# Retention stage of a decoder: an inverse square root moved to GpSimd, part of the low halves moved to VectorE

## The chip, the cores and the metric

One core of one Trainium2 chip runs the whole program. Its engines are TensorE (PE for the matmuls, PEld for the loading of stationary data), VectorE (DVE), ScalarE (ACT), GpSimd (POOL) and SyncE (SP, which issues most of the transfers). Each engine works through its own list of instructions in the order of that list; semaphores tie the lists together. The metric is the device time of one execution in microseconds (us), as the median of several executions. A unit below is always one piece of 128 x 512 scores.

## The reference

The input is `x` of shape (32, 128, 256), 32 sequences of 128 tokens, and a context of the same shape. Two decoder layers run in six stages: softmax attention, retention on the context, a routed SwiGLU mixture of experts, a Lie rotation with a codebook, attention with one key head, and a mixture of experts with SiLU. The change lies in the second stage alone. Per head `h` of 16 with 16 features, for a sequence `b`, the stage computes this:

```
xn    = layernorm(x[b])
q, k  = xpos(xn Wq), xpos_down(ctx[b] Wk)          # rotated by position
v     = ctx[b] Wv
o[h]  = (q k^T * decay mask of head h) v           # no softmax
o[h]  = (o[h] - mean(o[h])) / sqrt(var(o[h]) + eps)   # over the 16 features of each token and head
x[b] += (silu(xn Wg) * o) Wo
```

What matters for the change is the fifth line: for each token and head a variance of 16 features, and one over its square root.

## The kernel before, in words

`decoder` runs the six stages one after the other. `retention` (lines 1090 to 1676) works on 8 groups (`NG`) of 4 sequences. A group has 16 units (`UNITS`); a unit is 4 heads of one sequence, so its scores are a tile of 128 x 512. Eight units make a half of two sequences, counted by `m` (0 to 15), and the output of a half is one PSUM bank `pO` of 128 x 512; there are two such banks.

The order of the work is written out by hand as a software pipeline. Every engine runs the same counter `t` (`each_step`, from -48 to 167), and at each `t` it does what is due: `unit(t, lag)` gives the unit that is `t - lag`; `due(t, at)` gives group `g` when `t = at + 16 g`; `pair(t, first, second)` gives half `m = 2g` at `first + 16 g` and `m = 2g + 1` at `second + 16 g`. What stands first in `step` comes first on that engine. The steps of one unit `n`:

- step n, PE `score` writes `pS[n % 2]`; DVE `mask` (line 1399) multiplies it by the causal mask and writes `sim[n % 4]` in float32;
- step n+1, ACT `sim_high` (line 1541) writes `simh`, the float16 high half; POOL `low` (line 1637) writes `siml = sim - simh`, the float16 low half;
- step n+4, PE `retain` (line 1329) multiplies `simh` and `siml` with the values into `pO[m % 2]`.

`mask(n)` waits until `low(n - 4)` is done, since there are 4 `sim` buffers (`SIMS`), and `retain(n)` waits for `low(n)`. The function `by_dve` decides which engine does `low(n)`: DVE where `n % 16` is in `DVE_LOW`, which is empty, so POOL does all 128. The code of `low` on DVE (line 1405) exists already and runs at step n+2.

The normalisation of a half `m` (steps taken modulo 16, for the first half of a group, then for the second): ACT `square` at 14 and 6; DVE `vary` at 15 and 7 (a reduction, line 1410, and a multiply-add, line 1412, which writes `var`, 128 x 32); ACT `deviate` at 0 and 8 (a square root, line 1552, which needs another function table than SiLU); DVE `invert` at 0 and 8 (a reciprocal, line 1417); POOL `scale` at 1 and 9 (line 1645: gate times `inv`, 128 x 512); DVE `gated` at 3 and 11 (line 1423: `pO` times gate). The first `retain` of half m+2, PE's at step 4 or 12, waits for `gated(m)`, since it writes the same bank.

The other work on POOL in a group: `power_of_var` (line 1615, the layer norm's rstd as a power of -0.5, 128 x 4), `context_low` (1619), `add_turned` twice (1626, two instructions each), `low_part` twice (1632). `power` is a tile of 128 x 64 filled with -0.5 at the start. DVE takes the layer norm's statistics in `RowStats.combine` (lines 84 to 93) at step 8. The next groups' projections run beside the units of this group: their steps begin 48 before the group's own.

## Time and profile before

| | us |
|---|---|
| median of 3 runs | 1955.33 |
| lowest and highest | 1949.84, 1955.81 |
| the profiled execution, its time | 1949.84 |
| the profiled execution, its span | 1948.1 |
| busy in the span: PE, DVE, ACT, POOL | 1317.0, 1126.1, 713.2, 679.5 |
| retention's units, from the first mask to the last | 292.6 to 541.2 |
| retention's tail after them, to its last addition into X | 541.6 to 568.7 |

The span is what the hardware profiler recorded from the first instruction to the last; the execution's own time is 1.7 us more. Over the whole span no engine is busy even 70%, but that average runs over six stages with different limits. Only the stretch between 236 and 570 us belongs to retention, and only that stretch has to be read for this change. A row of a group of instructions gives the line, the engine, the operation, output and inputs with their shapes, the count, then busy time, mean ns of one, and the engine's idle time just ahead of them with what ended it.

### The profile page before, as it was taken

The page shows a single profiled execution, that of the slowest core. Times are in us where ns is not written, and L with a number is a line of the kernel's source. Part 1 is how long each engine was busy: PE and PEld are TensorE (multiplying, and loading weights), DVE is VectorE, ACT ScalarE, POOL GpSimd, SP SyncE. Part 2 cuts the span into 40 slices and gives each one's busy share as a digit, 9 for nine tenths or more (in the row PEclk, how much of TensorE's full clock was granted, in tenths as well). Part 3 has the DMA queues.
Part 4 walks back from the last instruction along what each step waited for, and adds up shares of the span by engine and source line. Part 5 has one row for each costly group of instructions (what it writes and reads, how often), then busy time and mean ns, then how long its engine had stood idle before and what let it go on. Part 6 is the DMA issues. An engine that isn't in the chain of part 4 may idle for free. (4 is left out here: it accounts for less than half of the span.)

```text
span 1948.1 us, 34577 instructions
## 1 busy us (share of the span) xinstructions
PE 1317.0 (68%) x12171; PEld 1017.7 (52%) x12172; DVE 1126.1 (58%) x2095; ACT 713.2 (37%) x1206; POOL 679.5 (35%) x599
## 2 busy tenths in 40 slices
PE   3777567788743003999999435784478883379997
PEld 2555335666633002999999335642356552246665
DVE  4777548777647531555555465348477764754444
ACT  2222335665511221444444111023266673223343
POOL 1111159998831483000000374006177795000000
PEclk9787788878765555999999755555787885579999
DMA  7200366455300461222211521003733310000000
GB/s 276 67 0 0 69 116 121 76 99 87 45 1 1 172 207 68 66 65 65 65 60 58 175 87 43 2 0 63 143 83 60 67 30 1 1 1 22 22 22 22
DMA packets 109788, 127.92 MB, mean 66 GB/s; under 512 B 11508, under 2 KB 97910, under 8 KB 107256
## 3 DMA queue, kind: packets, MB, share of 16 engines
q1 hardware_dynamic: 103544, 109.78, 23.8%
q0 software_dynamic: 6144, 16.79, 2.6%
q8 instruction: 65, 1.06, 0.2%
q14 instruction: 35, 0.29, 0.0%
HBM read 72.89 MB, written 45.61 MB: 61 GB/s over the span
## 5 line engine op out<-in xcount | busy, mean ns | idle before, releaser
L2598 POOL TENSOR_TENSOR q_pl<-q_ex,q_ph 128x512 f16<-128x512 f32 x128 | 147.0, 1162 | 40.5 <-ACT q_ph L2552 40.1
L1803 POOL DMA_INDIRECT l_XN<-slot_results,slot x32 | 32.6, 1019 | 353.0 <-POOLq L47 344.2
L1637 POOL TENSOR_TENSOR r_siml<-r_sim,r_simh 128x512 f16<-128x512 f32 x128 | 146.2, 1160 | 19.3 <-ACT r_simh L1541 19.0
L2401 DVE TENSOR_REDUCE q_mx<-q_pS 128x4 f32<-128x512 f32 x128 | 86.7, 685 | 74.4 <-PE q_pS L2329 73.7
L1399 DVE TENSOR_TENSOR r_sim<-r_pS,r_causal 128x512 f32<-128x512 f32 x128 | 86.6, 682 | 57.2 <-PE r_pS L1313 53.8
L966 PE MATMUL mt_pU<-mt_xh,mw_w 128*128 128x256 f16 x624 | 116.2, 274 | 1.5 <-DVE mt_xl L1054 1.5
L966 PE MATMUL mt_pV<-mt_xh,mw_w 128*128 128x256 f16 x624 | 116.2, 274 | 0.0
L1541 ACT ACTIVATE r_simh<-r_sim 128x512 f16<-128x512 f32 x128 | 80.0, 628 | 84.4 <-DVE r_sim L1399 81.5
L977 PE MATMUL mt_pY<-mw_w,mt_hh 128*128 x624 | 106.4, 273 | 1.0 <-DVE mt_hl L1068 1.0
L953 PE MATMUL mt_turn<-ident,mt_xin 128*128 128x128 f32 x156 | 24.0, 277 | 118.8 <-DMA mt_xin<-slot_rows 118.8
L2820 DVE TENSOR_TENSOR s_hc<-s_h,s_pC 128x512 f32<-128x512 f32 x64 | 44.0, 688 | 101.9 <-ACT s_h L2789 101.9
L2759 PE MATMUL s_pU<-s_XH,s_w 128*128 (+1 forms) x288 | 99.1, 386 | 2.6 <-PEq L2662 2.6
L2748 PE MATMUL s_pY<-s_w,s_hh 128*128 128x256 f16 x576 | 99.5, 273 | 0.7 <-DVE s_hl L2803 0.7
L2546 ACT ACTIVATE q_ex<-q_pE 128x512 f32<-128x512 f32 x128 | 76.6, 599 | 63.6 <-PE q_pE L2350 40.0
L761 POOL DMA_INDIRECT slot_rows<-mw_rows,slot x64 | 79.3, 1239 | 55.8 <-PEq L751 36.6
L2789 ACT ACTIVATE s_h<-s_pU,s_b 128x512 f32<-128x512 f32 x72 | 49.5, 688 | 127.1 <-PE s_pU L2759 127.1
L1022 ACT ACTIVATE mt_hh<-ahead 128x512 f16<-128x512 f32 x78 | 49.2, 630 | 121.0 <-DVE ahead L1063 121.0
L1060 DVE TENSOR_TENSOR ahead<-mt_pU,ahead 128x512 f32<-128x512 f32 x78 | 54.0, 692 | 68.2 <-ACT ahead L1016 68.2
L966 PE MATMUL mt_pU<-mt_xl,mw_w 128*128 128x256 f16 x312 | 85.6, 274 | 0.0
L966 PE MATMUL mt_pV<-mt_xl,mw_w 128*128 128x256 f16 x312 | 85.6, 274 | 0.0
L1068 DVE TENSOR_TENSOR mt_hl<-ahead,mt_hh 128x512 f16<-128x512 f32 x78 | 54.0, 693 | 54.3 <-ACT mt_hh L1022 54.3
L977 PE MATMUL mt_pY<-mw_w,mt_hl 128*128 x312 | 85.0, 273 | 0.0
(491 smaller groups left out, 4139.5 us busy)
## 6 DMA issues: line engine op xcount, KB each, us to landing
ahead<-in_L_ffn_W SPq DMA_DIRECT2D x12, 1024.0 KB, 5.1
slot_rows<-zeros SPq DMA_DIRECT2D x3, 3328.0 KB, 21.7
mt_xin<-slot_rows SPq DMA_DIRECT2D x39, 256.0 KB, 2.8
slot_results<-mt_yout SPq DMA_DIRECT2D x39, 256.0 KB, 2.2
r_kstack<-k_bounce SPq DMA_DIRECT2D x48, 128.0 KB, 4.8
r_qstack<-q_bounce SPq DMA_DIRECT2D x48, 128.0 KB, 6.1
q_Q<-m_bounce SPq DMA_DIRECT2D x24, 256.0 KB, 6.3
X<-in_x SPq DMA_DIRECT2D x4, 1024.0 KB
```

The lines of the kernel that those rows point to most:

```text
L761: pool.indirect_dma_start(rows[:, :], bass.IndirectOffsetOnAxis(ap=slot[:, k, b:b + 1], axis=0), rowsN[:, b, :], None).then_inc(scattered, 16)
L966: last = pe.matmul(ps[half][:, j, :], W[x][:, e, dc, cols], (xh, xl)[y][p][:, dc, :], start=(m == 0), stop=(m == len(steps) - 1))
L977: last = pe.matmul(pY[:, a, :], (hh, hl)[x][half][:, j, a * P:(a + 1) * P], W3[y][:, e, half * HALF + j, :], start=half == 0 and j == 0 an ...
L1060: dve.tensor_tensor(t_[half][:, :, :], pU[half][:, :, :], sg[half][:, :, :], ALU.mult).then_inc(t_done, 1)
L1399: dve.tensor_tensor(sim[n % SIMS][:, :].rearrange("p (h t) -> p h t", t=S), pS[n % 2][:, :].rearrange("p (h t) -> p h t", t=S), repeat(tab ...
L1541: act.activation(simh[n % RING][:, :], sim[n % SIMS][:, :], ACT.Copy).then_inc(s["simh"], 1)
L1637: pool.tensor_tensor(siml[n % RING][:, :], sim[n % SIMS][:, :], simh[n % RING][:, :], ALU.subtract)\
L2401: dve.tensor_reduce(mx[:, at:at + UNIT], pS[n % 2][:, :, :], AX, ALU.max).then_inc(s["taken"], 1)
L2546: act.activation(ex[n % 3][:, :], pE[n % 2][:, :], ACT.Exp, scale=ATT).then_inc(s["exp"], 1)
L2598: pool.tensor_tensor(pl[n % RING][:, :], ex[n % 3][:, :], ph[n % RING][:, :], ALU.subtract)\
L2748: last = pe.matmul(pY[:, b, :], (hh, hl)[x][j % RING][:, b * S:(b + 1) * S], W2[y][:, j, :], start=False, stop=False, skip_group_check=True)
L2759: last = pe.matmul(pU[j % RING][:, :], W1[x][:, j, dc, :], (XH, XL)[y][:, dc, bass.ds(g * GT, GT)], start=(n == 0), stop=(n == len(steps) ...
```

## The change

In `retention` two things change. First, ACT's `deviate` and DVE's `invert` go, with the tile `dev` and its semaphore; POOL gets an `invert` of its own, which waits for `var` and raises it to the power -0.5 in one instruction of 128 x 32, at the same steps 0 and 8, after POOL's other work of that step and ahead of `scale`. Second, `DVE_LOW` becomes (1, 4, 7, 10, 13), so of the 16 `low` of each group five run on DVE (steps 3, 6, 9, 12 and 15) and eleven stay on POOL. No transfer and no matmul is touched.

```diff
--- before.py
+++ after.py
@@ -1102,7 +1102,7 @@
     GATES = 4
     LAG = 4
     FIRST, LAST = -3, NG + 2
-    DVE_LOW = ()
+    DVE_LOW = (1, 4, 7, 10, 13)
     with ExitStack() as scope:
         c = Core(nc, scope, sems, "r_")
         names = "QKgVo"
@@ -1116,7 +1116,7 @@
             "weights_high weights_low v_summed v_centred tables_in bias_in bias_high bias_low made "
             "rstd shifted xn turned xh xl ctx_in ctx_h ctx_l k_projected k_cos k_sin k_added kh kl "
             "q_projected q_cos q_sin q_added qh ql gate_projected gate v_projected vh vl scored masked simh low_dve low_pool "
-            "retained squared var_sum var deviated inverted scaled gated gated_turned gh gl out_projected x_done").split()}
+            "retained squared var_sum var inverted scaled gated gated_turned gh gl out_projected x_done").split()}
         cleared = [c.sem(f"cleared{i}") for i in range(HALVES)]
         stored = {n: [c.sem(f"{n}_stored{i}") for i in range(2)] for n in "qk"}
         loaded = {n: [c.sem(f"{n}_loaded{i}") for i in range(HALVES)] for n in "qk"}
@@ -1142,7 +1142,7 @@
         sim = [c.sb(f"sim{i}", [P, UNIT * S]) for i in range(SIMS)]
         simh, siml = ([c.sb(f"{n}{i}", [P, UNIT * S], f16) for i in range(RING)] for n in ("simh", "siml"))
         sq = ahead.area[:, spare + DC * GT:spare + DC * GT + 2 * D].rearrange("p (h e) -> p h e", e=HD)
-        varsum, var, dev, inv = (c.sb(n, [P, 2, 2 * NH]) for n in ("varsum", "var", "dev", "inv"))
+        varsum, var, inv = (c.sb(n, [P, 2, 2 * NH]) for n in ("varsum", "var", "inv"))
         gh, gl = (c.sb(n, [P, DC, GT], f16) for n in ("gh", "gl"))
         pA4 = pA[:, :, :].rearrange("p a (b t) -> p (a b) t", t=D)
         pB4 = pB[:, :, :].rearrange("p a (b t) -> p (a b) t", t=D)
@@ -1411,10 +1411,6 @@
                     dve.wait_ge(s["var_sum"], m + 1)
                     dve.tensor_scalar(var[:, m % 2, :], varsum[:, m % 2, :], 1.0 / HD, LN_EPS * RET * RET, ALU.mult, ALU.add)\
                        .then_inc(s["var"], 1)
-
-                def invert(m):
-                    dve.wait_ge(s["deviated"], m + 1)
-                    dve.reciprocal(inv[:, m % 2, :], dev[:, m % 2, :]).then_inc(s["inverted"], 1)
 
                 def gated(m):
                     g, hf = m // 2, m % 2
@@ -1463,9 +1459,6 @@
                     m = pair(t, 15, 23)
                     if m is not None:
                         vary(m)
-                    m = pair(t, 16, 24)
-                    if m is not None:
-                        invert(m)
                     m = pair(t, 19, 27)
                     if m is not None:
                         gated(m)
@@ -1546,10 +1539,6 @@
                         act.wait_ge(s["var_sum"], m)
                     act.activation(sq[:, :, :], pO[m % 2][:, :].rearrange("p (h e) -> p h e", e=HD), ACT.Square)\
                        .then_inc(s["squared"], 1)
-
-                def deviate(m):
-                    act.wait_ge(s["var"], m + 1)
-                    act.activation(dev[:, m % 2, :], var[:, m % 2, :], ACT.Sqrt).then_inc(s["deviated"], 1)
 
                 def gated_high(g):
                     act.wait_ge(s["gated_turned"], DC * (g + 1))
@@ -1586,9 +1575,6 @@
                     m = pair(t, 14, 22)
                     if m is not None:
                         square(m)
-                    m = pair(t, 16, 24)
-                    if m is not None:
-                        deviate(m)
                     g = due(t, 34)
                     if g is not None:
                         gated_high(g)
@@ -1636,6 +1622,11 @@
                     pool.wait_ge(s["simh"], n + 1)
                     pool.tensor_tensor(siml[n % RING][:, :], sim[n % SIMS][:, :], simh[n % RING][:, :], ALU.subtract)\
                         .then_inc(s["low_pool"], 1)
+
+                def invert(m):
+                    pool.wait_ge(s["var"], m + 1)
+                    pool.tensor_tensor(inv[:, m % 2, :], var[:, m % 2, :], power[:, 0:2 * NH], ALU.pow)\
+                        .then_inc(s["inverted"], 1)
 
                 def scale(m):
                     g, hf = m // 2, m % 2
@@ -1666,6 +1657,9 @@
                     g = due(t, -17)
                     if g is not None:
                         low_part("q", g)
+                    m = pair(t, 16, 24)
+                    if m is not None:
+                        invert(m)
                     m = pair(t, 17, 25)
                     if m is not None:
                         scale(m)
```

POOL before, from step 0 to step 9 of a group (`r_kturned<-r_kturned,ahead` is `add_turned`, `r_siml` is `low`, `r_gate<-r_gate,r_inv` is `scale`, `r_rstd` the layer norm's power):

```order
L1626 TENSOR_TENSOR r_kturned<-r_kturned,ahead 128x512 x2
L1637 TENSOR_TENSOR r_siml<-r_sim,r_simh 128x512
L1645 TENSOR_TENSOR r_gate<-r_gate,r_inv 128x512
L1637 TENSOR_TENSOR r_siml<-r_sim,r_simh 128x512 x3
L1632 TENSOR_TENSOR r_ksplit<-r_kturned,r_ksplit 128x1024
L1637 TENSOR_TENSOR r_siml<-r_sim,r_simh 128x512 x4
L1615 TENSOR_TENSOR r_rstd<-r_rs_ve,power 128x4
L1637 TENSOR_TENSOR r_siml<-r_sim,r_simh 128x512
L1645 TENSOR_TENSOR r_gate<-r_gate,r_inv 128x512
```

POOL after, the same place:

```order
L1612 TENSOR_TENSOR r_kturned<-r_kturned,ahead 128x512 x2
L1628 TENSOR_TENSOR r_inv<-r_var,power 128x32
L1623 TENSOR_TENSOR r_siml<-r_sim,r_simh 128x512
L1636 TENSOR_TENSOR r_gate<-r_gate,r_inv 128x512
L1623 TENSOR_TENSOR r_siml<-r_sim,r_simh 128x512 x2
L1618 TENSOR_TENSOR r_ksplit<-r_kturned,r_ksplit 128x1024
L1623 TENSOR_TENSOR r_siml<-r_sim,r_simh 128x512 x2
L1628 TENSOR_TENSOR r_inv<-r_var,power 128x32
L1601 TENSOR_TENSOR r_rstd<-r_rs_ve,power 128x4
L1623 TENSOR_TENSOR r_siml<-r_sim,r_simh 128x512
L1636 TENSOR_TENSOR r_gate<-r_gate,r_inv 128x512
```

The power of 128 x 32 stands ahead of each half's `scale`, once behind `r_kturned` and once ahead of `r_rstd`; the runs of `low` are shorter.

DVE before, from the first half's `vary` on (`r_sim<-r_pS,r_causal` is `mask`, `r_gate<-r_pO,r_gate` is `gated`):

```order
L1410 TENSOR_REDUCE r_varsum<-ahead 128x32
L1412 TENSOR_SCALAR r_var<-r_varsum 128x32
L1399 TENSOR_TENSOR r_sim<-r_pS,r_causal 128x512
L79 BN_STATS r_rs_stat<-X 128x6
L1417 RECIPROCAL r_inv<-r_dev 128x32
L1399 TENSOR_TENSOR r_sim<-r_pS,r_causal 128x512
L79 BN_STATS r_rs_stat<-X 128x6
L1399 TENSOR_TENSOR r_sim<-r_pS,r_causal 128x512
L79 BN_STATS r_rs_stat<-X 128x6
L1399 TENSOR_TENSOR r_sim<-r_pS,r_causal 128x512
L1423 TENSOR_TENSOR r_gate<-r_pO,r_gate 128x512
```

DVE after, the same place:

```order
L1410 TENSOR_REDUCE r_varsum<-ahead 128x32
L1412 TENSOR_SCALAR r_var<-r_varsum 128x32
L1399 TENSOR_TENSOR r_sim<-r_pS,r_causal 128x512
L79 BN_STATS r_rs_stat<-X 128x6
L1399 TENSOR_TENSOR r_sim<-r_pS,r_causal 128x512
L79 BN_STATS r_rs_stat<-X 128x6
L1399 TENSOR_TENSOR r_sim<-r_pS,r_causal 128x512
L79 BN_STATS r_rs_stat<-X 128x6
L1399 TENSOR_TENSOR r_sim<-r_pS,r_causal 128x512
L1405 TENSOR_TENSOR r_siml<-r_sim,r_simh 128x512
L1419 TENSOR_TENSOR r_gate<-r_pO,r_gate 128x512
```

The reciprocal is gone, and a `low` stands between a `mask` and `gated`.

ACT before, from the second half's square on:

```order
L1547 ACTIVATE ahead<-r_pO 128x512
L1541 ACTIVATE r_simh<-r_sim 128x512 x2
L1503 ACTIVATE r_ch<-r_ctx 128x1024
L1552 ACTIVATE r_dev<-r_var 128x32
L1541 ACTIVATE r_simh<-r_sim 128x512 x3
L1535 ACT_TABLE_LOAD
L1535 ACTIVATE r_gate<-r_pA 128x1024
L1541 ACTIVATE r_simh<-r_sim 128x512
```

ACT after, the same place:

```order
L1540 ACTIVATE ahead<-r_pO 128x512
L1534 ACTIVATE r_simh<-r_sim 128x512 x2
L1496 ACTIVATE r_ch<-r_ctx 128x1024
L1534 ACTIVATE r_simh<-r_sim 128x512 x3
L1528 ACTIVATE r_gate<-r_pA 128x1024
L1534 ACTIVATE r_simh<-r_sim 128x512
```

The square root and the table load ahead of the gate's SiLU are gone, as is the load ahead of the first half's square root.

## Rows read from the trace of the kernel before

**Rows 1.** Retention in stretches of 1, 4, 1 and 2 groups; columns in the first line.

```profile
core 0: us, PE busy (x) PEld busy (x) DVE busy (x) ACT busy (x) POOL busy (x), PEclk, DMA share, GB/s
292.50:324.50 32.00, 23.72 (x316) 18.11 (x316) 23.87 (x37) 19.06 (x28) 30.15 (x25) 0.88 0.55 100
324.50:464.50 140.00, 113.10 (x1476) 90.42 (x1476) 106.01 (x175) 87.51 (x131) 129.01 (x105) 0.83 0.55 92
464.50:494.10 29.60, 25.62 (x364) 21.57 (x364) 21.21 (x31) 18.47 (x28) 26.00 (x23) 0.84 0.61 90
494.10:541.60 47.50, 33.01 (x544) 27.88 (x544) 31.66 (x51) 24.14 (x42) 39.55 (x36) 0.72 0.33 46
```

**Rows 2.** Instruction groups of POOL in 358.2 to 393.2 us.

```profile
L1637 POOL TENSOR_TENSOR r_siml<-r_sim,r_simh 128x512 f16<-128x512 f32 x17 | 19.6, 1162 | 1.8 <-ACT r_simh L1541 1.8
...
L1615 POOL TENSOR_TENSOR r_rstd<-r_rs_ve,power 128x4 f32<-128x4 f32 x1 | 1.0, 1020 | 0.9 <-DVE r_rs_ve L93 0.9
```

**Rows 3.** Waits of the whole retention stage: total us, times, longest.

```profile
ACT r_simh L1541 <- DVE r_sim L1399: 81.5, 81, 3.2
...
POOL r_siml L1637 <- ACT r_simh L1541: 19.0, 23, 2.3
...
DVE r_gate L1423 <- POOL r_gate L1645: 11.9, 11, 2.6
PE r_pO L1329 <- DVE r_gate L1423: 10.8, 9, 2.0
```

**Rows 4.** POOL groups by shape, whole kernel: the powers and a small addition.

```profile
L1615 POOL TENSOR_TENSOR r_rstd<-r_rs_ve,power 128x4 f32<-128x4 f32 x8 | 8.1, 1018 | 31.3 <-DVE r_rs_ve L93 31.3
...
L2097 POOL TENSOR_TENSOR ly_me<-ly_ss,ly_eps 128x4 f32<-128x4 f32 x8 | 2.3, 285 | 9.3 <-ACT ly_sq L2086 8.9
...
L1930 POOL TENSOR_TENSOR lo_vn<-lo_vss,lo_half 32x1 f32<-32x1 f32 x1 | 0.5, 540 | 2.0 <-DVE lo_css L1952 2.0
L1931 POOL TENSOR_TENSOR lo_cn<-lo_css,lo_half 64x1 f32<-64x1 f32 x1 | 0.5, 540 | 0.0
```

**Rows 5.** The instructions on `r_var`: duration min/median/max.

```profile
L1412 DVE TENSOR_SCALAR r_var<-r_varsum x16: 181/850/4477, 323.5 to 555.5; 128x32 f32<-128x32 f32 x16
```

**Rows 6.** Timeline of POOL, 333 to 341 us: start, length, instruction.

```profile
334.58 4.50 POOL L1637 TENSOR_TENSOR r_siml<-r_sim,r_simh 128x512 f16<-128x512 f32 x4
```

**Rows 7.** Timeline of DVE, same stretch.

```profile
334.64 4.48 DVE L1412 TENSOR_SCALAR r_var<-r_varsum 128x32 f32<-128x32 f32 x1
```

**Rows 8.** Timeline of POOL, 303 to 308 us.

```profile
301.86 4.50 POOL L1637 TENSOR_TENSOR r_siml<-r_sim,r_simh 128x512 f16<-128x512 f32 x4
```

**Rows 9.** Timeline of DVE, same stretch.

```profile
304.08 1.19 DVE L85 TENSOR_TENSOR r_rs_both<-r_rs_stat 128x4 f32<-128x4 f32 x1
305.19 1.19 DVE L86 TENSOR_TENSOR r_rs_dev<-r_rs_stat 128x4 f32<-128x4 f32 x1
```

**Rows 10.** A subtraction of one unit's size on DVE, in another stage.

```profile
L2803 DVE TENSOR_TENSOR s_hl<-s_hc,s_hh x72: 684/685/693, 1727.6 to 1936.6; 128x512 f16<-128x512 f32 x72
```

**Rows 11.** Instruction groups of ACT in the retention stage.

```profile
L1552 ACT ACT_TABLE_LOAD x6 | 7.7, 1283 | 0.1
L1535 ACT ACT_TABLE_LOAD x5 | 6.4, 1283 | 0.1
```

**Rows 12.** Timeline of POOL in the tail.

```profile
538.79 6.75 POOL L1637 TENSOR_TENSOR r_siml<-r_sim,r_simh 128x512 f16<-128x512 f32 x6
545.49 1.07 POOL L1645 TENSOR_TENSOR r_gate<-r_gate,r_inv 128x512 f32<-128x512 f32 x1
556.36 1.06 POOL L1645 TENSOR_TENSOR r_gate<-r_gate,r_inv 128x512 f32<-128x512 f32 x1 [9.81 <-DVE r_inv L1417]
```

**Rows 13.** Timeline of DVE in the tail.

```profile
542.49 0.85 DVE L1412 TENSOR_SCALAR r_var<-r_varsum 128x32 f32<-128x32 f32 x1
...
546.59 0.69 DVE L1423 TENSOR_TENSOR r_gate<-r_pO,r_gate 128x512 f32<-128x512 f32 x1 [2.59 <-POOL r_gate L1645]
...
555.45 0.18 DVE L1412 TENSOR_SCALAR r_var<-r_varsum 128x32 f32<-128x32 f32 x1
```

## The prediction

> **What bounds the kernel now.** Shares over the whole span say nothing of one stage, so I read first the busy time of each engine by stretch, retention alone [rows 1]. In the four groups with full work POOL is busy 129.0 of 140.0 us, 92%; DVE 106.0, PE 113.1, ACT 87.5. In the lighter groups of the last row POOL is still the densest, 39.6 of 47.5. Second, the groups on POOL [rows 2]: a `low` costs 1162 ns, 16 of them are over half of a group's 32, and POOL's idle time is 1.8 us waiting for a high half and 0.9 for the layer norm. Third, the waits of the stage [rows 3]. ACT's 81.5 us on DVE is slack: POOL, which takes what ACT makes, waits only 19.0 us for it; and the chain square, `var`, `scale`, `gated` shows twice, DVE 11.9 us for `scale` and PE 10.8 us for `gated`. So POOL sets the pace and this chain is only just covered. Time put on POOL is paid in full; time put into the chain is paid once its cover is gone.
>
> **Taken from ACT and DVE.** ACT loses 11 table loads of 1283 ns, 14.1 us, and 16 square roots [rows 11]; DVE loses 16 reciprocals. All of it is busy time of engines at 63% and 76% in the full groups [rows 1], and the idle time of ACT ahead of its high halves is 81.5 us [rows 3]. I count it as 0; what a load in a bad place may have cost POOL is bounded by POOL's 19.0 us of waits for ACT. The round trip DVE, ACT, DVE leaves the chain, which I count with the power.
>
> **Taken from POOL.** Of each 16 `low`, five go: 40 x 1.16 = 46 us over the stage, 5.8 per group.
>
> **The new power, 128 x 32, on POOL.** The trace has no such shape. It has the same operation at one column, 540 ns, and at four, 1018 ns [rows 4]; a plain addition of four columns takes 285. So it isn't flat: (1018 - 540) / 3 = 159 ns a column. A straight line gives 540 + 31 x 159 = 5.5 us. The bounds: no column after the fourth costs anything, 1.0 us; eight times the row of four, 8.1 us. In between, the excess over the addition shared by column, 285 + 32 x 183, gives 6.1. The two rows of one column have 32 and 64 partitions and the same 540 ns, so partitions don't matter and columns do. I take 5.5, as nothing shows the line bending. Sixteen of them are 88 us, about twice what POOL gives away.
>
> The Trainium skill (GPSIMD Engine Reference, § 3.1 Elementwise — side-by-side cycle accounting) counts about 2.6 cycles an element for an operation with two inputs; by that, an estimate for 28 more columns at the 1.2 GHz that its § 1 gives is 0.06 us, and the power would stay near 1.1 us. The 512-column `low` follows this rule, the step from one column to four does not; what the rule would make of the time is the first rival.
>
> **The `low` on DVE.** Alone, a subtraction of this shape takes 0.69 us there [rows 10]. But it reads two tiles in SBUF, beside a busy POOL. Two kinds of rows show what such neighbours do to each other. The two tiny additions of `RowStats.combine` (two inputs in SBUF, 0.16 us where POOL is quiet) took 1.19 us each, and the starts and ends match POOL's run of four `low` [rows 8, 9]: each waited for one of POOL's instructions to end. `vary`'s multiply-add of 128 x 32 took between 0.18 and 4.48 us [rows 5], and the 4.48 are exactly POOL's run of four [rows 6, 7]. I conclude that a `low` on DVE and an instruction on POOL don't overlap: POOL gives away 1.16 us and loses 0.69 back. The Trainium skill (SBUF — State Buffer, § Who interferes with whom) states it so: the two share one port pair, and an operation of DVE with two SBUF inputs and a GpSimd operation that reads SBUF exclude each other for a whole instruction. The trace agrees with 1.19 against 0.16 us. Bounds per `low`: 0 (full overlap) to 1.16 (DVE waits out one more of POOL's instructions, and its `mask`, queued behind, comes late enough to starve POOL for as long). I take 0.69.
>
> **The sum, by stretches of [rows 1].**
> - First group: no half is due for its power yet. POOL and DVE's `low` together 30.2 - 5.8 + 3.5 = 27.9 us against 32.0; PE and DVE, at 24, then set more of the pace, so I take 30: -2.
> - Four full groups: 129.0 - 20 x 1.16 + 8 x 5.5 + 20 x 0.69 = 163.6 us, and 4 for waits that remain (11.0 now; more work on POOL covers part): 167.6 against 140.0, +28. PE, DVE and ACT stay below this.
> - The next: 26.0 - 5.8 + 11.0 + 3.5 = 34.7, and 3 of waits: 37.7 against 29.6, +8.
> - The last two: 39.6 - 11.6 + 22.0 + 6.9 = 56.9, and 3: 60 against 47.5, +12. Here it's the chain more than the load. From `var` to `gated` stand the power, a `low` of 1.2, `scale` of 1.1 and `gated` of 0.7, some 8.4 us, for which the schedule leaves 4 steps, 6 us at 1.5 us a step. DVE stops at `gated` with the next masks behind it, and PE at the next `retain`.
> - The tail, nothing beside it. For the half before the last, `var` ends at 543.3, `scale` starts only at 545.5 behind six `low` [rows 12, 13]; with fewer of them the power may start near 543.5, ends at 549.0, `gated` starts near 550.1 instead of 546.6: +3.5. The last half's `var` ends at 555.6 and its `scale` starts at 556.4; now 5.5 us after: +4.7. Together +8.
>
> Sum: -2 + 28 + 8 + 12 + 8 = +54. The profiled execution took 1949.8 us, so 2004. It was the fastest of three; the median stands 5.5 higher. I name 2005. One microsecond more or less of the power is 16 us.
>
> **Rivals.**
> 1. The power stays near what four columns cost, 1.0 to 1.2 us. For it: much of an instruction on POOL can be fixed cost. Against it: 540 to 1018 ns for three columns. Then POOL and the `low` of DVE make 129.0 - 23.2 + 8.8 + 13.8 = 128.4 in the full groups, as now, but the round trip and the table loads have gone; in the first group -2, in the last two 39.6 - 11.6 + 4.4 + 6.9 = 39.3, as now. What can be won is a part of the 10.8 us for which PE waits for `gated`, and of POOL's 19.0: about 8 us, 1942. This rival ends on the other side; it decides below a power of 5.5 - 54 / 16 = 2.1 us.
> 2. The `low` on DVE overlaps with POOL after all, the rows of 1.19 us being something that only tiny instructions suffer. Then 35 `low` of the powered groups cost nothing, -24 us: 1980.
> 3. The power is dearer than the line (6.1 to 8.1 us: +10 to +42), or the blocked DVE holds up `mask` so that POOL starves. For it: the 4.48 us for which DVE let a run of POOL pass; a power ahead of `combine` at step 8 does the same with the next `mask` queued behind. 2015 to 2045, 2028 as its middle.
> 4. POOL's relief and the power cancel (a power near 2.1 us): 1950.
> 5. The power costs 2.5 to 4 us: 1957 to 1980.
>
> **How the numbers follow.** The forecast 0.45, with its own range 1990 to 2020; rival 1 0.09, rival 2 0.15, rival 3 0.20, rival 4 0.03, rival 5 0.08. A difference under 0.3%, some 6 us, can't be told from no change here. Faster is rival 1, 0.09; same is rival 4, 0.03; slower the rest, 0.88. The range leaves out rivals 1 and 4, the cheap half of 5 and the far end of 3: 1972 to 2040.
>
> **What would show it.** In the profile of the changed kernel: a group `r_inv<-r_var,power` x16 with a mean near 5.5 us (1.1: rival 1; over 6: rival 3). No `r_dev`, and no table load on lines of the gate. `r_siml` on DVE x40: a mean clearly over 0.69 us, at times several us, means exclusion; a mean of 0.69, with POOL's at 1.16, is rival 2. DVE's wait for `r_gate` well above 11.9 us, PE's for `gated` above 10.8. The four full groups in about 168 us instead of 140.0, POOL's own busy time near 150. From the last mask to the stage's last addition 8 us more. The forecast is wrong in kind if POOL isn't the densest engine afterwards, or if the stage is no longer than 277 us.

## The result, and the profile after

| | before | after |
|---|---|---|
| median, us | 1955.57 | 2030.52 |
| lowest to highest (4 runs each) | 1949.84 to 1956.74 | 2026.6 to 2033.78 |
| ratio, 95% interval | | 1.0389 (1.0362 to 1.0416) |

The change costs 75 us. In the profiled executions the last addition of the retention stage ends at 568.7 us before and at 646.5 after, which is 77.8 of the 82.4 us between these two executions (2032.2 us, span 2030.2, against 1949.8, the lowest of the kernel before). So the loss lies in this stage.

The stage by stretches, after: the first group, four full groups, the next, the last two, the tail (columns in the first line; answers to [rows 1]):

```profile
core 0: us, PE busy (x) PEld busy (x) DVE busy (x) ACT busy (x) POOL busy (x), PEclk, DMA share, GB/s
293.40:325.20 31.80, 24.19 (x316) 18.29 (x316) 27.70 (x42) 17.70 (x27) 27.75 (x21) 0.82 0.65 111
325.20:504.10 178.90, 119.59 (x1476) 93.44 (x1476) 122.48 (x187) 76.48 (x115) 153.66 (x93) 0.77 0.44 72
504.10:539.80 35.70, 25.56 (x354) 21.48 (x355) 24.46 (x34) 16.18 (x24) 30.73 (x19) 0.83 0.44 66
539.80:608.60 68.80, 35.89 (x573) 30.08 (x570) 37.08 (x57) 22.13 (x37) 52.55 (x31) 0.62 0.23 32
608.60:645.00 36.40, 16.24 (x108) 11.92 (x107) 7.37 (x11) 3.45 (x5) 15.30 (x6) 0.59 0.00 0
```

| stretch | before | forecast | after |
|---|---|---|---|
| first group | 32.0 | 30 | 31.8 |
| four full groups | 140.0 | 168 | 178.9 |
| the next | 29.6 | 38 | 35.7 |
| last two | 47.5 | 60 | 68.8 |
| tail, to the last addition (568.7 and 646.5) | 27.1 | 35 | 37.9 |

GpSimd is busy 153.7 us in the full groups, near the forecast of 150. But the stretch took 178.9, so it stood idle for 25 us, more than twice the 11.0 of before, while its load was said to set the pace. The power and VectorE's low halves (least, median and most of their durations, in ns; the first has no row before, its neighbours are in [rows 4]; the second answers to [rows 10]):

```profile
L1628 POOL TENSOR_TENSOR r_inv<-r_var,power x16: 5417/5426/5443, 326.5 to 627.5; 128x32 f32<-128x32 f32 x16
```

```profile
L1405 DVE TENSOR_TENSOR r_siml<-r_sim,r_simh x40: 679/682/2372, 296.9 to 608.5; 128x512 f16<-128x512 f32 x40
```

The power is 5426 ns. The waits of the stage after (to be read against [rows 3]; total us, times, longest):

```profile
ACT r_simh L1534 <- DVE r_sim L1399: 162.7, 85, 8.6
DVE r_gate L1419 <- POOL r_gate L1636: 58.3, 12, 7.6
...
PE r_pO L1329 <- DVE r_gate L1419: 50.6, 10, 7.4
POOL r_siml L1623 <- ACT r_simh L1534: 40.4, 19, 4.8
```

VectorE's wait for `scale` has grown from 11.9 to 58.3 us, TensorE's for `gated` from 10.8 to 50.6, ScalarE's for `mask` from 81.5 to 162.7, and GpSimd too waits twice as long for high halves, 40.4 us instead of 19.0. That last wait isn't the power's: it is 21.3 us with the power alone (e1 below) and 49.8 with VectorE's low halves alone (e2). What the stop at `gated` looks like in one half, GpSimd first, from the power of a half on (start, length, then the idle time ahead in brackets):

```profile
413.75 5.43 POOL L1628 TENSOR_TENSOR r_inv<-r_var,power 128x32 f32<-128x32 f32 x1
419.16 1.14 POOL L1623 TENSOR_TENSOR r_siml<-r_sim,r_simh 128x512 f16<-128x512 f32 x1
420.27 1.05 POOL L1636 TENSOR_TENSOR r_gate<-r_gate,r_inv 128x512 f32<-128x512 f32 x1
421.28 2.26 POOL L1623 TENSOR_TENSOR r_siml<-r_sim,r_simh 128x512 f16<-128x512 f32 x2
423.50 2.12 POOL L1618 TENSOR_TENSOR r_ksplit<-r_kturned,r_ksplit 128x1024 f16<-128x1024 f32 x1
428.25 1.16 POOL L1623 TENSOR_TENSOR r_siml<-r_sim,r_simh 128x512 f16<-128x512 f32 x1 [2.62 <-ACT r_simh L1534]
```

VectorE in the same stretch:

```profile
415.58 0.69 DVE L1399 TENSOR_TENSOR r_sim<-r_pS,r_causal 128x512 f32<-128x512 f32 x1 [0.20 <-PE r_pS L1313]
416.19 0.68 DVE L1405 TENSOR_TENSOR r_siml<-r_sim,r_simh 128x512 f16<-128x512 f32 x1
421.35 0.69 DVE L1419 TENSOR_TENSOR r_gate<-r_pO,r_gate 128x512 f32<-128x512 f32 x1 [4.48 <-POOL r_gate L1636]
421.96 1.22 DVE L1423 TENSOR_TENSOR r_gl<-r_pB,r_gh 128x1024 f16<-128x1024 f32 x1
423.09 0.68 DVE L1399 TENSOR_TENSOR r_sim<-r_pS,r_causal 128x512 f32<-128x512 f32 x1
...
426.81 0.69 DVE L1399 TENSOR_TENSOR r_sim<-r_pS,r_causal 128x512 f32<-128x512 f32 x1 [2.71 <-PE r_pS L1313]
```

TensorE in the same stretch:

```profile
416.59 0.63 PE L1313 MATMUL r_pS<-r_qstack,r_kstack 128*128 128x128 f16 x4
422.19 0.20 PE L1329 MATMUL r_pO<-r_v,r_simh 128*128 128x16 f16 x2 [4.97 <-DVE r_gate L1419]
...
425.98 0.42 PE L1349 MATMUL r_pB<-r_wo,r_gl 128*128 128x256 f16 x1
426.19 0.58 PE L1313 MATMUL r_pS<-r_qstack,r_kstack 128*128 128x128 f16 x4
```

VectorE has made its masks until 416.3, then its low half, and then stands at `gated` for 4.48 us, since the power, a `low` and `scale` are in front of it. In that time TensorE, whose next `retain` waits for the same `gated`, makes no scores. When `gated` is done at 422.0, VectorE has one score left to mask, and waits 2.71 us for the next; GpSimd, with the power long behind it, is idle for 2.62 us at 428.25. That second wait is not a price of the stop: TensorE first works through the output projection that stands ahead of the score, and the kernel before has the same wait in the same place:

```profile
397.96 0.69 DVE L1423 TENSOR_TENSOR r_gate<-r_pO,r_gate 128x512 f32<-128x512 f32 x1 [0.92 <-POOL r_gate L1645]
...
403.47 0.69 DVE L1399 TENSOR_TENSOR r_sim<-r_pS,r_causal 128x512 f32<-128x512 f32 x1 [2.76 <-PE r_pS L1313]
```

Over the whole stage VectorE waits 53.8 us for scores before and 52.9 after. What differs between the two places is the stop at `gated`, 4.48 us against 0.92. TensorE's own speed suffers as well: for the same matmuls of the four full groups its granted clock is 0.77 instead of 0.83 of full speed, and its busy time 119.6 us instead of 113.1 [rows 1]. What that adds to the time was not measured by itself.

### The profile page after: what moved, and what is told of

It is laid out like the page before. It is cut to its first block and busy times, and to the rows that moved or that the text cites. A ratio compares the mean times of both kernels' runs of the same rounds, so it can differ in the third digit from the quotient of the medians.

```text
span 2030.2 us, 34550 instructions
## 1 busy us (share of the span) xinstructions
PE 1330.6 (66%) x12171; PEld 1024.4 (50%) x12172; DVE 1156.5 (57%) x2119; ACT 695.9 (34%) x1179; POOL 729.3 (36%) x575
## 5 line engine op out<-in xcount | busy, mean ns | idle before, releaser
L2592 POOL TENSOR_TENSOR q_pl<-q_ex,q_ph 128x512 f16<-128x512 f32 x128 | 146.9, 1161 | 44.3 <-ACT q_ph L2546 43.7
L1797 POOL DMA_INDIRECT l_XN<-slot_results,slot x32 | 32.8, 1024 | 353.3 <-POOLq L47 344.6
L1534 ACT ACTIVATE r_simh<-r_sim 128x512 f16<-128x512 f32 x128 | 79.6, 627 | 173.4 <-DVE r_sim L1399 162.7
L1623 POOL TENSOR_TENSOR r_siml<-r_sim,r_simh 128x512 f16<-128x512 f32 x88 | 106.5, 1221 | 40.5 <-ACT r_simh L1534 40.4
L1399 DVE TENSOR_TENSOR r_sim<-r_pS,r_causal 128x512 f32<-128x512 f32 x128 | 86.5, 683 | 54.5 <-PE r_pS L1313 52.9
L953 PE MATMUL mt_turn<-ident,mt_xin 128*128 128x128 f32 x156 | 24.3, 280 | 119.6 <-DMA mt_xin<-slot_rows 119.6
L2540 ACT ACTIVATE q_ex<-q_pE 128x512 f32<-128x512 f32 x128 | 76.6, 598 | 67.3 <-PE q_pE L2344 44.2
L1329 PE MATMUL r_pO<-r_v,r_simh 128*128 128x16 f16 x1024 | 56.8, 173 | 64.2 <-DVE r_gate L1419 50.6
L1628 POOL TENSOR_TENSOR r_inv<-r_var,power 128x32 f32<-128x32 f32 x16 | 86.9, 5430 | 17.6 <-DVE r_var L1412 17.5
L2783 ACT ACTIVATE s_h<-s_pU,s_b 128x512 f32<-128x512 f32 x72 | 49.5, 687 | 127.2 <-PE s_pU L2753 127.2
L1329 PEld LDWEIGHTS r_pO<-r_v,r_simh 128*128 128x128 f16 x1024 | 51.9, 102 | 70.1 <-issue 52.7
```

The source lines that it names most:

```text
L1329: last = pe.matmul(pO[m % 2][:, b % 2 * D + h * HD:b % 2 * D + (h + 1) * HD], (simh, siml)[x][n % RING][:, j * S:(j + 1) * S], vs[y][g % K ...
L1399: dve.tensor_tensor(sim[n % SIMS][:, :].rearrange("p (h t) -> p h t", t=S), pS[n % 2][:, :].rearrange("p (h t) -> p h t", t=S), repeat(tab ...
L1534: act.activation(simh[n % RING][:, :], sim[n % SIMS][:, :], ACT.Copy).then_inc(s["simh"], 1)
L1623: pool.tensor_tensor(siml[n % RING][:, :], sim[n % SIMS][:, :], simh[n % RING][:, :], ALU.subtract)\
L1628: pool.tensor_tensor(inv[:, m % 2, :], var[:, m % 2, :], power[:, 0:2 * NH], ALU.pow)\
L2592: pool.tensor_tensor(pl[n % RING][:, :], ex[n % 3][:, :], ph[n % RING][:, :], ALU.subtract)\
```

## The experiments

Medians; each group of runs has the kernel before beside it, at 1954.2 to 1956.5 us.

| kernel | median, us | ratio to before, 95% interval | to before, us |
|---|---|---|---|
| the change | 2030.5 | 1.0389 (1.0362 to 1.0416) | +75 |
| e1: the power only | 2039.2 | 1.0417 (1.0400 to 1.0435) | +83 |
| e2: VectorE's low halves only | 1963.7 | 1.0037 (1.0021 to 1.0052) | +7 |
| e3: the change, a subtraction for the power | 1968.2 | 1.0055 (1.0038 to 1.0071) | +12 |
| e3b: the change, the power of 16 columns | 1991.6 | 1.0195 (1.0172 to 1.0218) | +37 |
| e4: the change, the power 2 steps earlier | 1995.8 | 1.0209 (1.0184 to 1.0234) | +39 |
| e5: the change, other low halves on VectorE | 2020.6 | 1.0334 (1.0314 to 1.0353) | +65 |
| e6: before, five low halves of each group made by nobody | 1948.9 | 0.9963 (0.9949 to 0.9977) | -6 |
| e7: before, the chain 2 steps earlier | 1961.8 | 1.0037 (1.0023 to 1.0051) | +7 |
| e10: e1, five low halves made by nobody | 2022.4 | 1.0357 (1.0313 to 1.0401) | +67 |
| e8: e4 with six low halves under the power | 1975.6 | 1.0117 (1.0075 to 1.0158) | +21 |
| e9: before, `retain` one step later | 1954.1 | 0.9998 (0.9979 to 1.0017) | -1 |
| e11: e8, `retain` one step later | 1975.1 | 1.0105 (1.0077 to 1.0132) | +21 |

Two theories stood against each other. L, the forecast's: GpSimd's load sets the pace, so each microsecond on it is paid. C: the chain from `var` to `gated` does, since VectorE and TensorE, each in its own order, stop behind it.

**e1, the power only.**

```diff
--- after
-    DVE_LOW = (1, 4, 7, 10, 13)
+    DVE_LOW = ()
```

> The power on GpSimd as in the changed kernel, all low halves on GpSimd as before (no low half on VectorE). Theory L (GpSimd's load sets the pace, and a low half on VectorE excludes GpSimd for its 0.69 us): GpSimd gets 40 x 1.16 = 46 us back and VectorE's 28 us go, so +18 over the changed kernel, about 2049. Theory C (the chain var, power, low, scale, gated sets the pace, since VectorE and TensorE stop behind gated): two low halves and the power stand in the chain in both kernels, GpSimd's extra 46 us fall partly into its 58 us of waits (17.5 for var, 40.4 for high halves), about 2035 to 2045, with VectorE's wait for scale near 58 us as in the changed kernel. A time below 2030 would say that the low halves on VectorE cost more than they give.

```profile
DVE r_gate L1419 <- POOL r_gate L1636: 74.1, 12, 8.7
...
POOL r_siml L1623 <- ACT r_simh L1534: 21.3, 22, 2.5
```

Measured 2039.2, where C had it; the 46 us that GpSimd has more than in the changed kernel cost 9 (8 by the last column). VectorE's wait for `scale` is 74.1 us, though, where C had it near 58.

**e2, the low halves only.**

```diff
--- before
-    DVE_LOW = ()
+    DVE_LOW = (1, 4, 7, 10, 13)
```

> The square root on ScalarE and the reciprocal on VectorE as before, five of sixteen low halves on VectorE as in the changed kernel. Theory L with exclusion: -46 + 28 = -18 us, about 1937. Theory of full overlap: -46 less what other engines then bound, about 1915 to 1925. Rival: VectorE's low halves stand behind GpSimd's runs for 1.2 to 2.4 us each and hold up the masks, so nothing is won, 1950 to 1960.

Measured 1963.7. Both versions of a gain are wrong, and the rival that named VectorE's masks is nearest, if 4 us too low. Half of the change that was to win 18 us loses 7. VectorE's 40 low halves take 44.4 us there instead of 40 x 0.69 = 28, so they do stand behind GpSimd's instructions.

**e3, a subtraction in the power's place.**

```diff
--- after
-                    pool.tensor_tensor(inv[:, m % 2, :], var[:, m % 2, :], power[:, 0:2 * NH], ALU.pow)\
+                    pool.tensor_tensor(inv[:, m % 2, :], power[:, 0:2 * NH], power[:, 0:2 * NH], ALU.subtract)\
```

> The changed kernel with a plain subtraction of 128 x 32 in the place of the power (the inverse deviation is then 0, so the stage's result is left out of the output), same steps, same waits. It takes the power's duration alone away, some 5.1 us of 5.4, sixteen times. By my sum (16 us for each us of the power) it is 82 us faster than the changed kernel: 1949. Theory C, in which each power also stops VectorE and TensorE and makes them start again: more than 82 us, 1925 to 1940, and VectorE's wait for scale falls from 58 us to under 12. If something else in the change costs time (low halves on VectorE), it stays above 1955.

```profile
L1628 POOL TENSOR_TENSOR r_inv<-power x16: 234/240/245, 330.6 to 574.3; 128x32 f32<-128x32 f32 x16
```

```profile
DVE r_gate L1419 <- POOL r_gate L1636: 6.6, 5, 2.4
```

Measured 1968.2: 5.2 us less, sixteen times, give back 62 us, 12 for each microsecond. That is less than L had (82) and less than C had (more than 82), so C in the form of "each microsecond and then some" falls too; e3b shows how. VectorE's wait for `scale` has fallen from 58.3 to 6.6 us, as C expected. The time stays above 1955, as the last sentence allowed, because of the low halves on VectorE (e2 has +7 alone). Against e2 it has neither table loads nor square roots nor reciprocals, and is still 4 us slower: taking those away, with even a cheap instruction and its wait on GpSimd in their place, wins nothing. What it would win with nothing in their place no run shows.

**e3b, the power on 16 columns.**

```diff
--- after
-                    pool.tensor_tensor(inv[:, m % 2, :], var[:, m % 2, :], power[:, 0:2 * NH], ALU.pow)\
+                    if m == 0:
+                        pool.memset(inv[:, :, :], 1.0).then_inc(s["cleaned"], 1)
+                        pool.wait_ge(s["cleaned"], 1)
+                    pool.tensor_tensor(inv[:, m % 2, 0:NH], var[:, m % 2, 0:NH], power[:, 0:NH], ALU.pow)\
```

> The changed kernel with the power on 16 of the 32 columns (the other 16 stay at 1, so that half of the inverse deviations are left out). The straight line through 540 ns at one column and 5426 ns at 32 gives 2.9 us for the power. The changed kernel against the one with a plain subtraction has cost 62 us for about 5.1 us of duration, 12 us for each us. If that slope is the same all the way, it is 2.5 x 12 = 31 us faster than the changed kernel: 2000. If a part of the power is covered by the four steps and only the rest is paid, the first half of its duration is cheap and the second dear: under 1995.

```profile
L1631 POOL TENSOR_TENSOR r_inv<-r_var,power x16: 2897/2902/2920, 327.7 to 592.0; 128x16 f32<-128x16 f32 x16
```

The three durations 0.24, 2.90 and 5.43 us give 1968.2, 1991.6 and 2030.5 us. The first 2.66 us of duration, sixteen times 42.6 us, cost 23.4 (0.55 of them); the next 2.52 us, 40.3 us, cost 38.9 (0.96). So a part of the first half is covered, and of the second nothing or nearly so. (The duration is as the straight line has it: 2.9 at 16 columns.)

**e4, the power 2 steps earlier.**

```diff
--- after
-                    m = pair(t, 15, 23)
+                    m = pair(t, 13, 21)
                     if m is not None:
                         vary(m)
...
-                    m = pair(t, 14, 22)
+                    m = pair(t, 12, 20)
                     if m is not None:
                         square(m)
...
-                    m = pair(t, 16, 24)
+                    m = pair(t, 14, 22)
                     if m is not None:
                         invert(m)
```

> The changed kernel with square, vary and the power each 2 steps earlier (12/20, 13/21, 14/22), scale and gated where they are. Same work on every engine. Theory L: the same, 2025 to 2035. Theory C: the chain from var to gated gets 2 steps more, about 4 us for each of 16 halves at most; the part of the 77 us that my sum didn't have (21 us) and more comes back, 1985 to 2010, VectorE's wait for scale under 30 us instead of 58.

```profile
PE r_pO L1329 <- DVE r_gate L1419: 27.4, 9, 4.0
...
DVE r_gate L1419 <- POOL r_gate L1636: 26.8, 11, 7.0
PE r_pO L1329 <- POOL r_siml L1623: 26.3, 18, 3.4
DVE r_sim L1399 <- POOL r_siml L1623: 23.9, 13, 3.0
```

Same instructions, same load on every engine, 35 us less: 1995.8. The two waits at the end of the chain have gone from 50.6 and 58.3 us to 27.4 and 26.8. L has no room for that; C has. But two other waits have come: at its new place the power holds up low halves on GpSimd, and VectorE's masks, which need a free `sim` buffer, wait 23.9 us for them instead of 1.0, TensorE 26.3 instead of 3.3. So the chain won more than the 35 us that are left.

**e5, VectorE's low halves under the power.**

```diff
--- after
-    DVE_LOW = (1, 4, 7, 10, 13)
+    DVE_LOW = (0, 1, 7, 8, 9)
```

> The changed kernel with another choice of the five units whose low half VectorE makes: 0, 1, 7, 8, 9 instead of 1, 4, 7, 10, 13. They fall into steps 2, 3, 9, 10, 11, where GpSimd has the power, and two of them (0 and 8) stood on GpSimd between the power and scale. Theory C (the stop at gated sets the pace): 1.16 us less in the chain of each half, -10 to -20 us, 2010 to 2020. Exclusion also under the power: VectorE's low halves would take up to 5 us each. No exclusion under the power (the changed kernel's trace shows 0.68 us there): all 40 between 0.68 and 0.75 us where they fall under it. Theory L: the load is the same, 2030.

```profile
L1405 DVE TENSOR_TENSOR r_siml<-r_sim,r_simh x40: 673/681/1442, 296.3 to 588.9; 128x512 f16<-128x512 f32 x40
```

10 us less, 2020.6, just outside the weak end of C (2010 to 2020). The longest low half on VectorE falls from 2372 to 1442 ns. Of these 40, 21 lie within a power and none of them takes over 0.68 us. In the table below VectorE has 9.4 us less busy time than in the changed kernel and 4.9 less at `gated`: the larger part is low halves that don't wait.

**e6, five low halves made by nobody** (`DROPPED` holds the units 1, 4, 7, 10, 13; TensorE multiplies what an earlier unit left in the buffer).

```diff
--- before
         def by_dve(n):
-            return n % UNITS in DVE_LOW
+            return n >= RING and n % UNITS in DROPPED
...
-                eng.wait_ge(s["low_dve"], lows_dve(n) + 1)
+                eng.wait_ge(s["simh"], n + 1)
```

> The kernel before without five of sixteen low halves (units 1, 4, 7, 10, 13 from the first ring on; their low half is left out and TensorE multiplies what an earlier unit left in the buffer). 39 x 1.16 = 45 us less on GpSimd, nothing more on VectorE. My first reading (GpSimd at 92% sets the pace): 1910 to 1925. Rival (the loop of mask, score and high half between VectorE, TensorE and ScalarE sets it, and GpSimd just fills it): 1945 to 1955, with GpSimd's waits for high halves rising from 19 us by over 30.

e6 between the same two times as the four full groups of before (its stage is shorter, so the stretch holds a little more work), columns as above:

```profile
324.50:464.50 140.00, 118.00 (x1518) 95.17 (x1517) 104.25 (x178) 90.50 (x136) 109.82 (x88) 0.80 0.57 96
```

```profile
POOL r_siml L1637 <- ACT r_simh L1541: 49.5, 24, 4.8
```

GpSimd's busy time in the same 140 us falls from 129.0 to 109.8, and the time of the kernel falls by 6 us, not by 45: GpSimd waits for high halves instead, 49.5 us where it was 19.0, as the rival on record had it. An engine that was busy 92% of the time was not what set the pace.

**e7, the kernel before with the chain 2 steps earlier** (as e4, `deviate` and `invert` at 14 and 22).

```diff
--- before
-                    m = pair(t, 15, 23)
+                    m = pair(t, 13, 21)
                     if m is not None:
                         vary(m)
-                    m = pair(t, 16, 24)
+                    m = pair(t, 14, 22)
                     if m is not None:
                         invert(m)
...
```

> The kernel before with square, vary, square root and reciprocal each 2 steps earlier. If the chain to gated costs something in the kernel before too (VectorE waits 11.9 us for scale, TensorE 10.8 for gated), up to 10 us faster: 1945. If these waits only stand in for others: the same, 1953 to 1958.

```profile
PE r_pO L1329 <- DVE r_gate L1423: 28.5, 9, 4.2
DVE r_gate L1423 <- POOL r_gate L1645: 27.6, 10, 4.1
```

7 us slower, which no theory had. TensorE waits 28.5 us for `gated` instead of 10.8, though the reciprocal comes earlier. VectorE's wait for `scale` grows by 15.7 us and its busy time falls by 7.6, as `var`'s multiply-add takes 4.9 us in all instead of 14.1. Why `scale` comes later against `gated` is open; it says that the place of these steps matters by itself, so that e4's 35 us are what the chain and this place make together.

**e10, the power with five low halves made by nobody** (e1 with e6's edit).

```diff
--- e1
-            return n % UNITS in DVE_LOW
+            return n >= RING and n % UNITS in DROPPED
...
-                eng.wait_ge(s["low_dve"], lows_dve(n) + 1)
+                eng.wait_ge(s["simh"], n + 1)
```

> The power on GpSimd as in the changed kernel, and the five low halves of each group made by nobody (left out from the first ring on, as in the kernel e6). Against the power alone (2039) GpSimd has 45 us less to do and VectorE nothing more. Theory C: GpSimd's load matters only where it stands in the chain or behind a late start: 10 to 25 us faster, 2015 to 2030, near the changed kernel's 2030. Theory L: 45 us faster, 1994.

Measured 2022.4, as C had it. With the power there GpSimd's load counts for more than without (17 of 45 us against 6), but still for under half. VectorE's wait for `scale` is 70.1 us there. The changed kernel, which has those low halves on VectorE, is 8 us slower.

**e8, e9, e11.** e8 puts e4 together with low halves on VectorE at the power's new place; e9 and e11 let TensorE ask one step later.

```diff
--- e4
-    DVE_LOW = (1, 4, 7, 10, 13)
+    DVE_LOW = (5, 6, 7, 13, 14, 15)
--- before (e9), e8 (e11)
-    LAG = 4
+    LAG = 5
```

> The changed kernel with square, vary and power 2 steps earlier (35 us faster alone) and VectorE's low halves under the power's new place, six of them now (units 5, 6, 7, 13, 14, 15). If the two gains add (-35 and -10), about 1985; if both shorten the same stop at gated, 1990 to 1996.

> The kernel before with TensorE's retain one step later (lag 5 instead of 4). The chain to gated and the low halves get a step of about 2 us more before TensorE asks for them (it waits 10.8 us for gated, 4.2 for low halves). If these waits are what holds the loop, 5 to 15 us faster, 1940 to 1950; if the loop of score, mask and the projections holds it, the same, 1950 to 1958.

> The kernel e8 (the chain 2 steps earlier, six low halves under the power; 1976) with TensorE's retain one step later (lag 5). TensorE asks for gated one step later, so its stop there shrinks by up to a step; VectorE's own stop at gated stays. If TensorE's stop is a part of what is left of the power's price: 5 to 15 us faster, 1960 to 1970. If VectorE's stop alone sets it: 1973 to 1979.

The waits in e8:

```profile
PE r_pO L1329 <- DVE r_gate L1419: 25.6, 9, 4.2
...
DVE r_gate L1419 <- POOL r_gate L1636: 24.3, 11, 4.6
...
DVE r_sim L1399 <- POOL r_siml L1623: 1.1, 1, 1.1
```

and in e11:

```profile
DVE r_gate L1419 <- POOL r_gate L1636: 24.2, 11, 4.6
...
PE r_pO L1329 <- DVE r_gate L1419: 3.4, 3, 1.6
```

e8 comes to 1975.6: the gains of 35 and 10 give 55 together, more than either number on record, and the change's loss is down from 75 to 21 us by a different order (and one more low half of each group on VectorE). The gains add to more than their sum because e8 also takes away what e4 had cost: the 23.9 us of VectorE's waits for GpSimd's low halves are 1.1 again. e9 is the same as before. In e11 TensorE's wait for `gated` falls from 25.6 to 3.4 us and the time doesn't move, while VectorE's stop at `gated` is 24.3 and 24.2 us. So TensorE's stop there isn't what is paid; its wait for free score buffers has grown from 13.1 to 24.2 us instead. VectorE's stop is what is left, but no run takes it away and keeps the power. No kernel that computes the reference's result beats the kernel before.

**VectorE's account.** VectorE makes every mask, in order, so its busy time and its waits add up to the stage. From the first mask to the last addition, in the profiled executions, us:

| kernel | stage | busy | wait at `gated` | wait for scores | other |
|---|---|---|---|---|---|
| before | 276.1 | 192.0 | 11.9 | 53.8 | 18.4 |
| e2 | 285.6 | 221.8 | 5.3 | 42.6 | 15.9 |
| e3 | 291.3 | 220.7 | 6.6 | 48.9 | 15.1 |
| e3b | 313.4 | 216.9 | 30.0 | 50.1 | 16.4 |
| the change | 353.0 | 220.2 | 58.3 | 52.9 | 21.6 |
| e1 | 360.5 | 190.5 | 74.1 | 65.8 | 30.1 |
| e4 | 324.5 | 214.2 | 26.8 | 44.3 | 39.2 |
| e5 | 339.5 | 210.8 | 53.4 | 54.4 | 20.9 |
| e7 | 282.9 | 184.4 | 27.6 | 54.7 | 16.2 |
| e8 | 299.0 | 213.6 | 24.3 | 44.2 | 16.9 |

Such an account adds up for any engine and doesn't show a cause by itself; the edits do. From before to the change the stage grows by 76.9 us: 28.2 are work on VectorE, with the time that its low halves stand behind GpSimd, 46.4 the stop at `gated`, and the wait for scores doesn't grow (in e1, with all low halves on GpSimd, it does, by 12.0). From e3 to the change, where the duration of one instruction differs, 51.7 of 61.7 us are the stop at `gated`.

## Why the prediction was right or wrong

The forecast of slower, and the range, held: 2031 where 2005 was named, in 1972 to 2040, 75 us of loss against 54. The likeliest case was to lie between 1990 and 2020, and it doesn't. That the time lies inside the range is partly luck: the low halves were priced 25 us too cheap, and the price of the power came out near the measured one by a mechanism that the runs refute. (The 2005 is also 4 us under its own sum: 54 on a median of 1955 is 2009.)

- **The power's duration was right.** The straight line through one and four columns gave 5.5; measured 5.43, and 2.90 at half the columns. Rival 1, the flat cost, is out, and rivals 4 and 5 with it.
- **"So POOL sets the pace" was wrong.** This is the step that failed. e6 takes 45 us from GpSimd and wins 6. The sign that the prediction named for it, that GpSimd is the densest engine afterwards, holds (153.7 of 178.9 us) and so was no test of it. GpSimd's 92% was read as a limit because its own idle time was small; but a wait of 19.0 us in total for ScalarE [rows 3] was already a sign that it follows the loop of score, mask and high half. Relief that hasn't been tried is worth what the next limit leaves, here 6 us.
- **So two terms had the wrong size.** Five low halves off GpSimd: -46 in the sum, -6 measured (e6), -17 with the power there (e10 against e1). The same on VectorE: +28 in the sum; measured +13 (e2 against e6) or +8 (the change against e10). Together -18 in the sum, +7 measured in the kernel before (e2). These 25 us are more than the whole miss of 21; all the rest of the change was to cost 72 and cost 68.
- **The power's price was about right in size, not in working.** The sum had 16 us for each microsecond, all the way, by load. Measured 12 on average: 9 for the first half, 15 for the second (e3, e3b). It is paid mostly in VectorE's stop behind `gated`, a stop that the sum had only in the last two groups. By terms: -6 for the relief, +13 for VectorE's part, +4.5 for the move from two engines to GpSimd with a cheap operation (e3 against e2), +62 for the power's 5.2 us. These are the steps of one way from before to the change, so that they add up to its 75 says nothing for them; another order of the steps could split it otherwise (e10 has VectorE's part at +8).
- **Table loads, square roots and reciprocals at 0: not contradicted.** 14.1 us of loads went from ScalarE and nothing came back (e3 against e2), but e3 has a cheap instruction and its wait on GpSimd in their place.
- **The exclusion of the two engines was right for plain operations and wrong for the power.** The rows are in the last section. Rival 3's second half, VectorE blocked by the power, thus didn't occur, though its time, 2028, is nearest to the measured one: the right number for a reason that the trace refutes. Rival 2, full overlap, isn't what the other low halves show: they have a mean of 1.27 us.
- **The first group**: 30 forecast, 31.8 measured; the relief there won 0.2 us of 2. **The last two groups**: the chain was said to be the limit, with 8.4 us from `var` to `gated`. The timeline shows 5.43 + 1.15 + 1.05 + 0.69 from the power of 596.29 on, so this was right. The stop was under-sized: of 8.4 us the schedule was to cover 6, and VectorE's waits at `gated` there went from 3.5 to 21.0 us, over 5 for each of four halves: 68.8 instead of 60. Its wait for scores went from 10.3 to 9.3. **The tail**: +8 forecast, +10.8 measured (37.9 less 27.1). VectorE there, `var` and `gated` of the half before the last and of the last:

```profile
609.85 0.42 DVE L1412 TENSOR_SCALAR r_var<-r_varsum 128x32 f32<-128x32 f32 x1
617.90 0.69 DVE L1419 TENSOR_TENSOR r_gate<-r_pO,r_gate 128x512 f32<-128x512 f32 x1 [7.63 <-POOL r_gate L1636]
...
627.22 0.18 DVE L1412 TENSOR_SCALAR r_var<-r_varsum 128x32 f32<-128x32 f32 x1
634.07 0.69 DVE L1419 TENSOR_TENSOR r_gate<-r_pO,r_gate 128x512 f32<-128x512 f32 x1 [6.67 <-POOL r_gate L1636]
```

From `var`'s end to `gated` pass 7.6 and 6.7 us. Before it was 3.2 and, by `var`'s end at 555.6 and `scale` from 556.4 to 557.4, 1.8 [rows 12, 13]: +4.4 and +4.9 where the sum had +3.5 and +4.7. Of the other 1.5 us, 1.2 lie between the last `gated` and the last addition, 11.2 us before and 12.4 after; why isn't shown.

## What to carry to other kernels

Before load is moved from the engine that looks full, take it away altogether for one run: if the time doesn't fall, that engine follows another, however full it is. In engines that work in a fixed order, a slow operation costs what its consumers can't step around: here VectorE's stop at the multiplication that needs its result. Before an idle time behind such a stop is put down to it, look at the same place in the kernel before: here 2.71 us behind the stop looked like its price, and 2.76 us had been there already. Such an operation belongs as early as its input allows, with little between it and its consumer, and with the work that it then holds up on another engine; order and that took the loss from 75 to 21 us here. With the cheap operations on the two other engines the same move cost 7 us (e7), so a new place has to be measured.

## What the runs showed of the hardware that was not expected

A power on GpSimd doesn't hold up a subtraction on VectorE, and a plain operation does. In the changed kernel on GpSimd:

```profile
432.78 5.43 POOL L1628 TENSOR_TENSOR r_inv<-r_var,power 128x32 f32<-128x32 f32 x1 [1.32 <-DVE r_var L1412]
...
452.63 2.13 POOL L1618 TENSOR_TENSOR r_qsplit<-r_qturned,r_qsplit 128x1024 f16<-128x1024 f32 x1
454.71 1.61 POOL L1623 TENSOR_TENSOR r_siml<-r_sim,r_simh 128x512 f16<-128x512 f32 x1
```

and on VectorE:

```profile
433.76 0.16 DVE L84 TENSOR_TENSOR r_rs_apart<-r_rs_stat 128x4 f32<-128x4 f32 x1
...
435.58 0.68 DVE L1405 TENSOR_TENSOR r_siml<-r_sim,r_simh 128x512 f16<-128x512 f32 x1
...
452.93 2.37 DVE L1405 TENSOR_TENSOR r_siml<-r_sim,r_simh 128x512 f16<-128x512 f32 x1
```

At 432.78 GpSimd starts its power, and inside its 5.43 us VectorE runs a tiny addition of two tiles in SBUF in 0.16 us and a low half in 0.68 us. At 452.93 a low half meets GpSimd's plain subtraction of 128 x 1024, takes 2.37 us instead of 0.68, and GpSimd's own low half at 454.71 then takes 1.61 instead of 1.16. Of the changed kernel's 40 low halves on VectorE, 14 lie within a power and none of these takes over 0.68 us; the other 26 have a mean of 1.27. The Trainium skill (SBUF — State Buffer, § Who interferes with whom) has an instruction of VectorE with two inputs in SBUF and one of GpSimd that reads SBUF exclude each other for the whole instruction. The plain operations agree, 2.37 against 0.68 us; the power, which reads 32 columns of two tiles, does not, 0.68 us beside it. That the pair is held only while data are read is my guess from this; no run here shows it.

A power on GpSimd costs 540 ns at one column, 1018 at four [rows 4], 2902 at 16 and 5426 at 32, with 128 partitions from the second on: 157 to 159 ns for each column after the first, where a plain subtraction of 128 x 32 takes 240 ns in all.
